# A first stage in 32 equal steps, with the values kept on chip at 17 columns a head

## The edit

The values of all four batches stay in one buffer on chip, `v_all`: 16 features and one column of ones a head, one head behind the other. There are no stores and no loads of values any more. The product with the values still takes 32 columns from where a head starts, so the last 15 are those of the next head; they land in rows of the result that are not read. The first stage is one stream of 32 steps: in each, PE projects the values of one tile, turns the tile four ahead and makes one product. ACT writes the high part straight from the product with the bias, DVE forms the rest from the product and the high part, ACT rounds the middle part, DVE subtracts the low one. The factor of the queries is multiplied into their weights once. POOL has only the reciprocal deviations left, in lots of four tiles. There are 8 buffers of parts in place of 4, and the first 8 tiles of x come in two loads.

In the kernel before, the parts were made so (removed):

```diff
-            def high(b, i):
-                dve.wait_ge(full_ready.sem, full_ready.of(b, i))
-                dve.wait_ge(parts_stored[i % 4], b * (32 * NI // 4) + 32 * (i // 4 + 1))
-                dve.tensor_copy(parts[:, i % 4, 0, :], full[:, i % 4, :]).then_inc(high_ready.sem, 1)
-
-            def mid_low(b, i):
-                dve.wait_ge(rest_ready.sem, rest_ready.of(b, i))
-                dve.tensor_copy(parts[:, i % 4, 1, :], rest[:, i % 4, :]).then_inc(mid_ready.sem, 1)
-                dve.wait_ge(mid_ready.sem, mid_ready.of(b, i))
-                dve.tensor_tensor(parts[:, i % 4, 2, :], rest[:, i % 4, :], parts[:, i % 4, 1, :],
...
```

Core of the rest:

```diff
-def load_values(sp, a, stacks, g):
-    sp.dma_start(stacks[2][:, g % SLOTS], a["v_scratch"][g]).then_inc(stacks[3][g % SLOTS], 16)
 def load_stack(sp, a, stacks, g):
...
-    load_values(sp, a, stacks, g)
...
+        v_all = stacks[2]
+        v_tiles = v_all[:, 0:TILES * H1 * (HD1 + 1)].rearrange("p (t h w) -> p t h w", t=TILES, h=H1)
...
+            def load_x(t0, t1, which):
+                flat = a["x"].rearrange("b (t p) d -> p (b t) d", p=P)
+                sp.dma_start(x_all[:, t0:t1, :], flat[:, t0:t1, :]).then_inc(x_in[which], 16)
+            def store_parts(g):
+                b, i = g // NT, g % NT
+                m, c0 = i % TC, (i // TC) * CH
+                sp.wait_ge(low_ready.sem, low_ready.of(0, g))
+                for half in range(2):
+                    group = b * NG + (m % KD) * 2 + half
+                    sp.dma_start(a["qk_scratch"][m // KD, group, :, :, c0:c0 + CH].rearrange("s f t -> f s t"),
+                                 parts[half * GF:(half + 1) * GF, g % NT]).then_inc(parts_stored[g % 4], 16)
...
+            load_x(0, TC, 0)
+            load_x(TC, NT, 1)
             w_dma = [
+                sp.dma_start(w_v[:, :, :], a["wv"].rearrange("(k p) n -> p k n", p=P)),
...
+            for g in range(TILES):
+                if g == TC:
+                    sp.wait_ge(x_in[0], 32)
+                    load_x(3 * NT, 4 * NT, 0)
+                if g:
+                    store_parts(g - 1)
+                if g == NT + 1:
+                    for s in parts_stored:
+                        sp.wait_ge(s, 32 * 3)
+                if NT + 2 <= g < NT + 2 + len(TERMS):
+                    load_term(sp, a, stacks, 0, g - NT - 2)
...
+            def copy_v(t):
+                dve.wait_ge(v_ready.sem, v_ready.of(0, t))
+                dve.tensor_tensor(v_tiles[:, t, :, 0:HD1], v_ps[t % 2][:, 0:D].rearrange("p (h d) -> p h d", h=H1),
                                   b_v[:, :].rearrange("p (h d) -> p h d", h=H1), ALU.add).then_inc(v_copied.sem, 1)
...
+            def take_rest(g):
+                dve.wait_ge(high_ready.sem, high_ready.of(0, g))
+                dve.scalar_tensor_tensor(out=rest[:, g % 4, :], in0=qk_ps[g % 2][:, :], scalar=b_qk[:, g % TC:g % TC + 1],
+                                         in1=parts[:, g % NT, 0, :], op0=ALU.add, op1=ALU.subtract).then_inc(rest_ready.sem, 1)
+            def low(g):
+                dve.wait_ge(mid_ready.sem, mid_ready.of(0, g))
+                dve.tensor_tensor(parts[:, g % NT, 2, :], rest[:, g % 4, :], parts[:, g % NT, 1, :],
                                   ALU.subtract).then_inc(low_ready.sem, 1)
...
+            for c in range(NC):
+                for t in range(c * TC, c * TC + TC):
+                    statistics(t)
+                averages(c)
             for t in range(TC):
-                normalise(0, t)
+                normalise(t)
             dve.wait_ge(weights_in, 96)
-            dve.tensor_scalar(b_qk[:, 0:KD], b_qk[:, 0:KD], HD1 ** -0.5, None, ALU.mult).then_inc(scaled_bias, 1)
-            for b in range(B - 1):
-                batch(b, True)
-            batch(B - 1, False)
+            dve.tensor_scalar(b_qk[:, 0:KD], b_qk[:, 0:KD], HD1 ** -0.5, None, ALU.mult).then_inc(scaled, 1)
+            dve.tensor_scalar(w_qk[:, :, 0:D], w_qk[:, :, 0:D], HD1 ** -0.5, None, ALU.mult).then_inc(scaled, 1)
+            normalise(TC)
+            dve.wait_ge(scaled, 2)
+            for g in range(TILES):
+                copy_v(g)
+                if g:
+                    take_rest(g - 1)
+                if g + 1 + TC < TILES:
+                    normalise(g + 1 + TC)
+                for t in ([2 * TC + 2 * g, 2 * TC + 2 * g + 1] if g < 2 else []) + ([g + 11] if g else []):
+                    if t < TILES:
+                        statistics(t)
+                if g == 1:
+                    averages(2)
+                if g >= TC and g % TC == 0 and g // TC + 2 < CHUNKS:
+                    averages(g // TC + 2)
+                if g:
+                    low(g - 1)
+            take_rest(TILES - 1)
+            low(TILES - 1)
...
+            for c in range(CHUNKS):
+                s = slice(c * TC, c * TC + TC)
+                pool.wait_ge(averaged.sem, averaged.of(0, c * TC + TC - 1))
+                pool.tensor_scalar(var_eps[:, s], mean_var[:, s, 1], EPS, None, ALU.add).then_inc(var_ready.sem, 1)
+                pool.wait_ge(var_ready.sem, var_ready.of(0, c))
+                pool.tensor_tensor(rstd[:, s], var_eps[:, s], neg_half[:, 0:TC], ALU.pow).then_inc(rstd_ready.sem, 1)
...
+            def high(g):
+                act.wait_ge(qk_ready.sem, qk_ready.of(0, g))
+                act.wait_ge(parts_stored[g % 4], 64 * (g // NT) + 32)
+                act.activation(parts[:, g % NT, 0, :], qk_ps[g % 2][:, :], ACT.Identity, bias=b_qk[:, g % TC:g % TC + 1])\
+                    .then_inc(high_ready.sem, 1)
+            def mid(g):
+                act.wait_ge(rest_ready.sem, rest_ready.of(0, g))
+                act.copy(parts[:, g % NT, 1, :], rest[:, g % 4, :]).then_inc(mid_ready.sem, 1)
...
+            for g in range(TILES):
+                if g + TC < TILES:
+                    copy_turned(g + TC)
+                if g:
+                    mid(g - 1)
+                high(g)
+            mid(TILES - 1)
...
+            def project_qk(g):
+                c, m = g // TC, g % TC
+                pe.wait_ge(xn_t_ready.sem, xn_t_ready.of(0, c * TC + TC - 1))
+                pe.wait_ge(rest_ready.sem, rest_ready.of(0, g - 2))
...
+            for g in range(TILES):
+                project_v(g)
+                if g + TC < TILES:
+                    turn(g + TC)
+                project_qk(g)
...
+                g = r * SLOTS + slot
+                tile = (g // NG * NT + kt) * H1 + g % NG * HG
                 for h in range(HG):
-                    mm = pe.matmul(o_ps[h * VW:(h + 1) * VW, q0:CH], v_sb[:, slot, kt, h * VW:(h + 1) * VW],
+                    v0 = (tile + h) * (HD1 + 1)
+                    mm = pe.matmul(o_ps[h * VW:(h + 1) * VW, q0:CH], v_all[:, v0:v0 + VW],
...
-                stacks.append(inner.enter_context(nc.sbuf_tensor("v_sb", [P, SLOTS, NT, HG * VW], F32)))
+                stacks.append(inner.enter_context(nc.sbuf_tensor("v_all", [P, B * NT * H1 * (HD1 + 1) + VW], F32)))
...
```

More of the change, by code:

```diff
@@ L108, in prepare @@
         sem = lambda name: ctx.enter_context(nc.semaphore(name))
+        count = lambda name, credit=0: Count(sem(name), B * NT, credit)
+        TILES, CHUNKS = B * NT, B * NC
         w_qk = sb("w_qk", [P, KD, 2 * D])
@@ L114, in prepare @@
         stats = sb("stats", [P, NT, 6])
[L115 to L119, removed]
+        mean_var = sb("mean_var", [P, TILES, 2])
+        var_eps = sb("var_eps", [P, TILES])
+        rstd = sb("rstd", [P, TILES])
         xn = sb("xn", [P, 2, D])
-        xn_t = sb("xn_t", [P, KD, T])
-        full = sb("full", [P, 4, CH])
+        xn_t = sb("xn_t", [P, KD, NT, P])
         rest = sb("rest", [P, 4, CH])
-        parts = sb("parts", [P, 4, 3, CH], BF16)
-        v_out = sb("v_out", [P, NT, H1, VW])
+        parts = sb("parts", [P, NT, 3, CH], BF16)
         turned = [ps(f"turned{i}", [P, CH]) for i in range(2)]
@@ L130, in prepare @@
         weights_in = sem("weights_in")
-        x_in = sem("x_in")
-        scaled_bias = sem("scaled_bias")
+        x_in = [sem(f"x_in{i}") for i in range(2)]
+        scaled = sem("scaled")
         ones_set = sem("ones_set")
[L134 to L149, removed]
@@ L150, in prepare @@
-        low_ready = Count(sem("low_ready"), NI, 4)
-        v_stored = [sem(f"v_stored{i}") for i in range(NT)]
+        counted = count("counted")
+        averaged = count("averaged")
+        var_ready = count("var_ready")
+        rstd_ready = count("rstd_ready")
+        xn_ready = count("xn_ready")
+        turned_ready = count("turned_ready", 2)
+        xn_t_ready = count("xn_t_ready", 2)
+        v_ready = count("v_ready")
+        v_copied = count("v_copied", 2)
+        qk_ready = count("qk_ready", 8)
@@ L152, in prepare, with x_landed @@
+        high_ready = count("high_ready")
+        rest_ready = count("rest_ready", 2)
+        mid_ready = count("mid_ready")
+        low_ready = count("low_ready")
+        v_all = stacks[2]
```

(121 more changed lines are left out.)

46 lines of the change are left out of this document (8 added, 38 removed).

## What the kernel has to compute

```python
h = layernorm(x)                                   # no gain or bias
q, k, v = h @ wq + bq, h @ wk + bk, h @ wv + bv    # to [4, 16 heads, 1024, 16]
scores = q @ k.T / 4 + causal_mask
x = x + (softmax(scores) @ v) @ wo + bo
x = x + ffn(layernorm(x))                          # the two layers: ffn(h) adds to its own h
```

## Baseline

| what | value |
|---|---|
| median of 3 executions | 2241.6 us (2238.93 to 2245.87) |
| the profiled execution: its own time | 2234.72 us |
| the profiled execution: span | 2233.0 us |
| busy over the span: PE, DVE, ACT, POOL | 1979.4, 1458.8, 1242.5, 798.4 us |
| mean granted TensorE clock | 0.965 |
| first 300 us: low part L258, 32 times | 1317 ns each |
| first 300 us: subtraction on POOL L313, 32 times | 1262 ns each |
| first 300 us: copies of L338 (ACT), L252 and L256 (DVE) | 688, 419 and 416 ns each |
| first 300 us: L246 values, L240 normalise (DVE) | 421 and 405 ns each |
| weight loads of the product with the values, L649, 1,536 in all | 109 ns each in the first 300 us |
| stores of values, 32 of 256 KB; loads of values, 16 of 512 KB | 4.0 and 10.2 us to landing |

### One profiled run, no edit

How to read it: one execution, slowest core, us unless ns; L and a number is a source line. 1 busy time by engine, 2 the same in 40 slices (tenths; PEclk the granted TensorE clock), 3 DMA queues, 4 the chain that set the end, 5 groups by cost and what they waited for, 6 DMA issues and landing times.

```text
span 2233.0 us, 36428 instructions
## 1 busy us (share of the span) xinstructions
PE 1979.4 (89%) x12096; PEld 1251.3 (56%) x12096; DVE 1458.8 (65%) x3958; ACT 1242.5 (56%) x2980; POOL 798.4 (36%) x663
## 2 busy tenths in 40 slices
PE   5768899999987737999999999999999999999898
PEld 2432233333322525676676676667777677667666
DVE  5768888888882536657656656755755755756754
ACT  1213666666665315745755755764754764764663
POOL 3342311121131336415515515515604613623620
PEclk9987999999999969999999999999999999999999
DMA  5867545544621632000000000022000000000000
GB/s 154 213 155 141 140 70 86 84 64 69 124 88 25 194 102 81 1 29 11 1 29 10 1 25 15 1 69 95 25 20 20 20 20 19 20 20 20 20 2 29
DMA packets 124457, 129.00 MB, mean 58 GB/s; under 512 B 50460, under 2 KB 101232, under 8 KB 123248
## 3 DMA queue, kind: packets, MB, share of 16 engines
q1 hardware_dynamic: 123696, 117.75, 22.6%
q0 software_dynamic: 576, 8.91, 1.0%
HBM read 75.51 MB, written 50.86 MB: 57 GB/s over the span
## 4 chain that ended last, share of the span: by engine, by line
PE 38%; DVE 11%; ACT 7%; issue 5%; POOL 2%; DMA 0%; DVEq 0%; SPq 0%; POOLq 0%; ACTq 0%
PE qkv_ps L1350 5%; PE s_ps L1454 5%; DVE rot_s L1904 4%; PE s_ps L1396 3%; PE o_ps L1535 3%; PE pt_ps L1535 3%; PE pt_ps L1467 3%; PE qkv_ps L1412 3%; PE o_ps L1492 3%; DVE p_sb L1913 3%; ACT p_sb L1648 3%; PE pt_ps L1454 2%; PE o_ps L1454 2%; PE s_ps L1412 2%; POOL inv_norm L1798 2%
## 5 line engine op out<-in xcount | busy, mean ns | idle before, releaser
L727 ACT ACTIVATE probs<-st_ps 128x512 f32<-128x512 f32 (+3 forms) x768 | 329.8, 494 | 166.1 <-PE st_ps L635 165.6
L1350 PE MATMUL qkv_ps<-w_qkv,x_parts 128*128 128x512 f32 x1152 | 309.6, 412 | 32.6 <-DVE x_parts L1878 23.4
L1648 ACT ACTIVATE p_sb<-p_sb,negmax 128x256 f32<-128x256 f32 (+1 forms) x512 | 249.2, 489 | 62.3 <-DVE negmax L1913 62.0
L620 PE MATMUL s_ps<-k_stack,q_stack 96*128 96x512 bf16 (+3 forms) x768 | 242.5, 347 | 38.9 <-DVE piece_negmax L772 25.3
L772 DVE CUSTOM_DVE_ANT_0 seen<-s_ps,causal 128x128 f32<-128x128 f32 (+3 forms) x512 | 233.6, 484 | 42.7 <-PE s_ps L620 42.5
L1350 PEld LDWEIGHTS qkv_ps<-w_qkv,x_parts 128*128 128x128 f32 x1152 | 212.7, 194 | 80.2 <-issue 38.5
L635 PE MATMUL st_ps<-q_stack,k_stack 98*128 98x512 bf16 (+3 forms) x768 | 241.3, 335 | 13.4 <-ACT probs L727 10.1
L1913 DVE CUSTOM_DVE_ANT_0 p_sb<-s_ps,band 128x256 f32<-128x256 f32 (+1 forms) x512 | 185.4, 401 | 89.2 <-PE s_ps L1396 86.2
L854 POOL TENSOR_SCALAR_AFFINE_SELECT probs<-probs 128x512 f32<-128x512 f32 x128 | 81.5, 637 | 414.8 <-ACT probs L727 414.8
L1806 POOL TENSOR_TENSOR rot_c<-qn,turn_by 128x512 f32<-128x512 f32 x128 | 178.6, 1415 | 130.2 <-PE turn_ps L1376 104.4
L1664 ACT COPY p_t<-pt_ps 128x512 f32<-128x512 f32 (+1 forms) x256 | 143.2, 559 | 128.8 <-PE pt_ps L1467 127.4
(11 more groups left out here) (146 smaller groups left out, 3488.5 us busy)
## 6 DMA issues: line engine op xcount, KB each, us to landing
qk_scratch<-parts SPq DMA_DIRECT2D x64, 192.0 KB, 2.8
q_stack<-qk_scratch SPq DMA_DIRECT2D x96, 128.0 KB, 6.3
k_stack<-qk_scratch SPq DMA_DIRECT2D x96, 128.0 KB, 6.9
w_ffn<-ffn_weights POOLq DMA_DIRECT2D x4, 2176.0 KB, 11.5
v_scratch<-v_out SPq DMA_DIRECT2D x32, 256.0 KB, 4.0
v_sb<-v_scratch SPq DMA_DIRECT2D x16, 512.0 KB, 10.2
x_in<-xt_scratch SPq DMA_DIRECT2D x16, 512.0 KB, 4.1
ffn_weights<-w_high SPq DMA_DIRECT2D x2, 2176.0 KB, 8.2
```

The costliest lines, as they stand in the source:

```text
L620: pe.matmul(s_ps[i % 3][:, 0:kw], q_stack[0:STK, slot, h, qt * P:(qt + 1) * P], k_stack[0:STK, slot, h, k0:k0 + kw], start=True, stop=True ...
L727: act.activation(probs[:, n % 3, h, q0:CH], st_ps[i % 3][:, q0:CH], ACT.Exp).then_inc(exp_done.sem, 1)
L1350: mm = pe.matmul(qkv_ps[:, part * CH:(part + 1) * CH], x_parts[:, w % XR, xp, k, :], w_qkv[:, wp, k, part * INNER:(part + 1) * INNER], sta ...
L1648: act.activation(p_sb[:, u % 4, h, k0:PW], p_sb[:, u % 4, h, k0:PW], ACT.Exp, scale=-1.0, bias=negmax[:, u % 4, h:h + 1], accum_out=total[ ...
```

## On the chip

Run time went down by 2.3%.

| | before | after |
|---|---|---|
| median of the executions timed together, 4 each | 2240.26 us | 2187.72 us (2186.37 to 2190.24) |
| ratio | | 0.9767, 95% interval 0.9739 to 0.9796 |
| the profiled execution: its own time | 2234.72 us | 2186.37 us |
| first product of the second stage starts at | 160.48 us | 112.84 us |
| from there to the end of the span | 2072.5 us | 2071.8 us |

The kernel became 52.5 us faster by the medians and 48.4 us by the spans of the two profiled executions. All but 0.8 us of the 48.4 lie ahead of the second stage's first product (160.48 - 112.84 = 47.6 us). The profiled execution of before lies 5.5 us under its median and the one of after 1.4 us under its own, which is the difference between the two figures. No trace was kept of an execution of before near its median, so where those 4.1 us lie is not shown.

The account below looks back on a forecast made before the run. PE was to bound the first stage: 32 steps of 2.9 us less four turns, 91 us, ending the last product near 111 instead of 150 us. 38 us gained, less 2 for waits, gave 2205 us (2191 to 2221, 8 in 10).

Parts of the forecast that it names:

- PE becomes the limit at 2.9 us a step: First stage: products every 1.94 us plus a value tile up to 1.03 us make about 2.9 us a step on PE.
- The 2.65 us of DVE: First stage: a DVE step of values, rest, normalise, statistics and low part takes 2.65 us and fits in PE's 2.9 us.
- Each engine waits for the other because PE makes four value tiles at once: From 22 to 150 us, PE busy 95.47 and DVE 91.66 of 128 us: four value tiles, then four products split on DVE.
- GpSimd's subtraction slows DVE's low part from 0.69 to 1.52 us: First stage: DVE's low part takes 1.52 us while GpSimd subtracts beside it, 0.69 us once GpSimd has finished.
- The first value product starts about half a microsecond earlier: Opening, from 19.90 us: halved loads of x win about a microsecond, scaling the weights takes half of it back.
- The tail stays: End of first stage: from the last low part to the second stage, 154.86 to 160.48 us, nothing changes.
- Two microseconds taken off for waits at the ends of lots of four tiles: First stage: 2 us taken off the 38 us gained, for waits at chunk ends.
- Values on chip: Value stores and loads are off the path; removing them only makes DMA queues lighter.
- The strongest way to the other side: Products with the values: 1,536 weight loads at multiples of 17 columns cost 60 ns more each, 92 us, giving 2296 us.

## Afterwards

### Why the prediction was right in its direction and too small

**The main cause.** The first stage lost its waits of PE for DVE, and it lost them by the order of the steps first, by the split of the work second. In the kernel before PE was idle for 32.5 of the 130.5 us between its first value product and its last product of queries and keys: 17.1 us for DVE's copies of values, since four value tiles came in a row and PE has two buffers (banks) for them, and 15.4 us for a tile that DVE normalised only after the parts of the product before. In the changed kernel PE is busy in all of the 90.25 us. Measured by the start of the second stage, the old order alone put back into the changed kernel cost 20.1 us, the old split of the parts alone 6.9 us, and both 42.0 of the 47.6 us. So 15 us of the gain belong to neither alone: with both put back PE stood for 1.52 us while the low part of 1.52 us ran ahead of the tile that PE needed.

**PE becomes the limit at 2.9 us a step: right.** A step measured 2.80 us, and the stretch 90.25 us where 91 was predicted. The 2.65 us of DVE fitted in it, as predicted; in a step of the middle DVE waits 0.34 us for the value product.

**Each engine waits for the other because PE makes four value tiles at once: half of it.** The waits were there, but with the new split the four tiles in a row alone cost 4.1 us. The rest of the 20.1 us that the whole old order cost came only when the order inside a step was put back as well: PE makes its product and then turns a tile that DVE normalises in that same step, instead of one ahead. That order, behind 15.4 us of PE's waits in the kernel before, the prediction did not name.

**GpSimd's subtraction slows DVE's low part from 0.69 to 1.52 us: right, but worth little by itself.** An operation on GpSimd that nothing waits for, put beside the changed kernel's low part, brought it from 0.69 to 1.31 us, and cost 7.4 us in all. The Trainium skill, "SBUF — State Buffer", section "SBUF: two separate sides", says that a GpSimd operation that reads SBUF and a VectorE operation with two inputs in SBUF hold a shared pair of ports in turn, each for its whole length. The traces agree: the low part (two SBUF inputs) took 1.31 us and 1.52 us beside GpSimd operations of 1.37 and 1.26 us. The prediction put no price on the relief of DVE. The first reckoning of one, by a sum of DVE's records, gave 3.69 us for a step with the old split and 28 us in all; the trace has 3.02 us for such a step, and the old split alone cost 6.9 us.

**The first value product starts about half a microsecond earlier: this step failed.** The prediction took one microsecond for the halved load of x and gave half of it back for scaling the weights. It started 4.8 us earlier, 15.12 us in place of 19.90. The statistics start at 7.56 us in place of 9.68, so the smaller transfer gave 2.1 us. The prediction left out what hangs on the half: four statistics instead of eight ahead of the first deviations (1.40 us in place of 2.71), the deviations worked out on GpSimd while DVE goes on with the other four, and no copies of mean and deviation. The first tile is normalised at 11.22 us where it was 15.98. The scaling of the weights held nothing up: from PE's first turn to its first value product it is 3.46 us and was 3.45 us.

**The tail stays: this step failed for the part that it left out.** What the prediction called the tail, from the last low part to the second stage, did stay: 5.3 us (from 107.57) where it was 5.6. But it counted from the last product, and took what lies between that and the last low part as unchanged. That piece was 4.5 us and is 2.2 us, so that from the end of the last product to the second stage 10.1 us became 7.5 us. In the kernel before DVE had three low parts to start after the last product had ended, the first two of them 1.52 us long; now it has two, of 0.69 us. With the old split alone put back these 7.5 us were 10.8 us, with only the GpSimd operation added 9.8 us.

**Two microseconds taken off for waits at the ends of lots of four tiles: there are none.** The list of PE's waits holds none inside the changed stretch.

**The sum.** Measured are 4.8 us of the opening, 130.5 - 90.25 = 40.2 us of the stretch and 2.6 us between the last product and the second stage, 47.6 us. The prediction's own terms are 0.5, 130.5 - 91 = 39.5 and 0; it wrote them down as 38 and withheld 2 for the waits at the ends of lots, which makes 36. The missing 11.6 us are then 4.3 of the opening, 2.6 between the last product and the second stage, 0.7 of the stretch, 2 lost in writing 40 as 38, and the 2 withheld. With 0.8 us behind the stage the two traces differ by 48.4 us. The medians differ by 52.5 us, as the profiled execution of before was 5.5 us under its median and that of after 1.4 us under its own; no step of the prediction bears on these 4.1 us, and their place is not shown. The range ended 3.3 us above the median that came, so the failed steps and this difference together carried the time out of it.

**Values on chip: right, they were off the path.** With 32 stores of 256 KB put back into the changed kernel the second stage began 0.5 us later and the time was 2188.60 us in place of 2187.72, at 258 GB/s in place of 167 between 20 and 100 us. The loads of values were not put back; behind the start of the second stage the kernel takes 2071.8 us without them and took 2072.5 us with them. The products with the values, whose weights now start at multiples of 17 columns, did not slow down: 166.1 us busy in place of 165.7. The strongest way to the other side, 60 ns more for each weight load, did not happen: the 1,536 loads take 108 ns in the median, where they took 109.

**Left open.** PE's records of the stage add up to 97.95 us before and 90.25 us after. Part of the 7.7 us is the clock: two pairs of value tiles took 3.62 and 3.59 us where the others took 1.97, which is 3.3 us, at a granted clock of 0.53. The mean granted clock was 0.97 in that stretch and is 1.00 now, and an estimate from that share, 0.03 x 130.5 = 3.9 us, is near it. A part may be the ends of matmuls that stand alone; it was not separated. The order was put back as a whole (values in fours, and within the step), and with the new split only the fours were also measured alone, 4.1 us. That leaves 16 us for the order within the step on top of the fours; by itself it was not run. Nor was the load of x in one piece put back: its 4.8 us are read from the timelines.

### What to carry to other kernels

When two engines in a row are each three quarters busy, look in the list of waits for what each waits for, before summing their work: here the sum of either engine (92 us and 98 us) was well under the 130 us that passed, and it was order that stood between. Give every step the same mix, and let an engine make one step ahead what its consumer needs, ahead of the work that nobody waits for; then even a split that takes DVE 0.2 us a step more than PE needs cost 7 us here, 3.3 of them behind the last product, where in the old order it cost 22. The Trainium skill, "Perfetto Trace Analysis", section "Optimization Strategy", says that a kernel whose busiest engine changes over time may gain by interleaving those regimes; with the new split the one value tile a step in place of lots of four was worth 4.1 us here, with the old split 13.0 us (132.70 less 119.74).

### What the runs showed of the hardware that was not expected

- The records of DVE operations that follow each other mostly overlap by some 0.08 us (0.42 us long, 0.34 us apart), so that the six of one step add up to 3.41 us where the step took 3.02. Step times are to be read from start to start.
- It is not a fixed operation that GpSimd slows, but the one that it meets. With the old split put back alone its subtraction fell at another place in the step, and for 25 of 32 products the low part took 0.69 us, while the cast from float32 to bf16 took 1.05 us in most of them in place of 0.42.
- In the kernel before PE stood idle seven times ahead of a pair of value tiles. After two of these waits, both of 2.06 us, the granted clock of the next 3.4 us was about 0.53, and the pair took 3.59 and 3.62 us in place of 1.97. After the other five, two of 2.06 and three of 2.97 us, it stayed at full speed. So the length of the wait alone did not decide it; what did is not shown.
- Transfers close to full did no harm to PE's stream: with the stores of values put back, at a DMA share of 0.94, the step stayed at 2.80 us.
